# A fused block with three norms: norm statistics moved from GpSimd to VectorE, a two-row bias product made 128 rows, and new orders

## The edit

Three things are changed. `row_parts` and the operations that make the base of the first norm's power move from GpSimd's list to VectorE's, eight operations becoming six; the powers, the shifts and the upper levels of the tree stay on GpSimd. The bias product of y gets weights and data of 128 rows, of which 126 are zero. The lists of all four engines are put in another order (only the steady loops of GpSimd and VectorE are shown; the lists of ScalarE and TensorE change in the same manner).

```diff
-        ones2r, yb_both = sb("ones2r", [2, P], F32R), sb("yb_both", [2, D], F32R)
+        ones_r, yb_both = sb("ones_r", [P, P], F32R), sb("yb_both", [P, D], F32R)
...
-        bias_in, ones2 = tree_a[0:2, 2, :], tree_a[0:2, 3, 0:P]
-        yb_sum, yb_high = ss[0:2, 0, 0:D], lh[0][0:2, 0, 0:D]
+        bias_in, ones = tree_a[0:2, 2, :], tree_a[:, 3, 0:P]
+        yb_sum, yb_high = ss[:, 0, 0:D], lh[0][:, 0, 0:D]
...
-            def row_parts(c, sums, parts, parts_n, negm, eps):
-                mean_e, dev_e, mean_o, dev_o = (sums[:, :, i] for i in (1, 2, 4, 5))
-                g.tensor_tensor(parts[:, 0, :], mean_e, mean_o, ALU.subtract).then_inc(parts_n, 1)
-                g.tensor_tensor(parts[:, 2, :], dev_e, dev_o, ALU.add).then_inc(parts_n, 1)
...
-                g.tensor_scalar(negm, parts[:, 1, :], -0.5, None, ALU.mult).then_inc(parts_n, 1)
...
-            for s in range(4, N + 2):
+            for s in range(4, N + 3):
-                x_parts(s)
+                add_x(s - 3)
+                norm0_ratio(s - 1)
                 norm0_scale(s)
-                x1_row_parts(s - 2)
                 norm_1_scale(s - 2)
-                add_x(s - 2)
                 tree_top(s - 1)
-                h_row_parts(s - 1)
                 norm_h_scale(s - 1)
-                norm0_ratio(s)
...
-            v.memset(ones2, 1.0).then_inc(ones_set, 1)
+            v.memset(ones[:, :], 0.0).then_inc(zeros_set, 1)
+            v.memset(yb_sum, 0.0).then_inc(zeros_set, 1)
+            dve.wait_ge(zeros_set, 1)
+            v.memset(ones[0:2, :], 1.0).then_inc(ones_set, 1)
...
-            v.tensor_copy(ones2r[:, :], ones2).then_inc(ones_ready, 1)
+            v.tensor_copy(ones_r[:, :], ones[:, :]).then_inc(ones_ready, 1)
...
+            def row_parts(c, sums, sums_n, parts, parts_n, negm, eps):
+                dve.wait_ge(sums_n, 2 * c + 2)
+                mean_e, dev_e, mean_o, dev_o = (sums[:, :, i] for i in (1, 2, 4, 5))
+                v.tensor_tensor(parts[:, 0, :], mean_e, mean_o, ALU.subtract).then_inc(parts_n, 1)
+                v.tensor_tensor(parts[:, 1, :], mean_e, mean_o, ALU.add).then_inc(parts_n, 1)
+                v.scalar_tensor_tensor(out=parts[:, 2, :], in0=dev_e, scalar=D * eps, in1=dev_o,
+                                       op0=ALU.add, op1=ALU.add).then_inc(parts_n, 1)
+                dve.wait_ge(parts_n, 6 * c + 1)
+                v.scalar_tensor_tensor(out=parts[:, 3, :], in0=parts[:, 0, :], scalar=0.25, in1=parts[:, 0, :],
+                                       op0=ALU.mult, op1=ALU.mult).then_inc(parts_n, 1)
+                dve.wait_ge(parts_n, 6 * c + 3)
+                v.tensor_scalar(negm, parts[:, 1, :], -0.5, None, ALU.mult).then_inc(parts_n, 1)
+                dve.wait_ge(parts_n, 6 * c + 4)
+                v.scalar_tensor_tensor(out=parts[:, 4, :], in0=parts[:, 2, :], scalar=1.0 / D, in1=parts[:, 3, :],
+                                       op0=ALU.mult, op1=ALU.add).then_inc(parts_n, 1)
...
+            def x_parts(c):
+                if has(c):
+                    wait(dve, ln0_q, 2 * c)
+                    row_parts(c, sums0, ln0_sums, parts0, ln0_parts, negm0[:, :], 0.0)
+                    dve.wait_ge(ln0_parts, 6 * c + 6)
+                    var = parts0[:, 4, :]
+                    v.tensor_scalar(base0[:, 0, :], var, 1.0 + EPS, EPS * EPS, ALU.mult, ALU.add).then_inc(ln0_base, 1)
+                    v.tensor_scalar(base0[:, 1, :], var, EPS, None, ALU.add).then_inc(ln0_base, 1)
...
             for s in range(5, N + 4):
+                tree_bottom(s - 3)
                 turn_sum(s - 2, 0)
                 hidden_low(s - 4, 1)
                 inner_weight(s - 3)
                 turn_sum(s - 2, 1)
                 inner_shift(s - 3)
+                hidden_low(s - 4, 2)
                 gated(s - 3)
                 fraction(s - 2)
-                hidden_low(s - 4, 2)
                 first_residual(s - 3)
                 hidden_low(s - 4, 3)
                 x1_row_sums(s - 3)
+                x_parts(s - 1)
                 times_sine(s - 2)
+                x1_row_parts(s - 3)
                 times_cosine(s - 2)
...
                 x_sums(s)
                 h_row_sums(s - 2)
+                h_row_parts(s - 2)
                 hidden_low(s - 3, 0)
                 output(s - 4)
-                tree_bottom(s - 2)
...
-                        ins = t_.matmul(b_tok[:, t, :], ones2r[:, :], yb_both[:, :], start=False, stop=True,
+                        ins = t_.matmul(b_tok[:, t, :], ones_r[:, :], yb_both[:, :], start=False, stop=True,
```

More of the change, by code:

```diff
@@ L170, in block_kernel @@
             sem(n) for n in ("head_bias_mm", "head_bias", "hid_bias_mm", "hid_bias"))
-        ones_set, ones_ready, scale_row_ready, phz_scaled = (
-            sem(n) for n in ("ones_set", "ones_ready", "scale_row_ready", "phz_scaled"))
+        zeros_set, ones_set, ones_ready, scale_row_ready, phz_scaled = (
+            sem(n) for n in ("zeros_set", "ones_set", "ones_ready", "scale_row_ready", "phz_scaled"))
         fc_b_loaded, rows_loaded = sem("fc_b_loaded"), sem("rows_loaded")
@@ L336, in norm0_ratio @@
                     g.tensor_tensor(q[:, :], q[:, :], pow0[:, 1, :], ALU.mult).then_inc(ln0_q, 1)
[L338 to L341, removed]
             def norm_h_scale(c):
                 if has(c):
-                    pool.wait_ge(h_parts, 8 * c + 8)
+                    pool.wait_ge(h_parts, 6 * c + 6)
                     wait(pool, hn_ready, 2 * c)
@@ L349, in norm_h_scale @@
                     g.tensor_tensor(shift_h[:, :], negm_h[:, :], pow_h[:, :], ALU.mult).then_inc(h_shift, 1)
[L351 to L354, removed]
             def norm_1_scale(c):
                 if has(c):
-                    pool.wait_ge(x1_parts, 8 * c + 8)
+                    pool.wait_ge(x1_parts, 6 * c + 6)
                     wait(pool, xn2_ready, 2 * c)
@@ L605, in _ @@
             vector_columns()
+            phase_weight_high()
             normalise0(0, 0)
-            phase_weight_high()
+            normalise0(0, 1)
+            x_high(0, 0)
             y_weight_high()
-            normalise0(0, 1)
-            copy_routers()
-            x_high(0, 0)
             x_high(0, 1)
             x_affine(0, 0)
-            gate_weight_high()
[L615 to L622, removed]
+            x_affine(0, 1)
+            hidden_weight_high()
+            round_turns(0, 0)
+            round_turns(0, 1)
+            copy_routers()
+            absolute(0, 0)
+            cosine(0, 0)
+            silu_y(0, 0)
+            sine(0, 0)
+            copy_leaves()
+            absolute(0, 1)
+            gate_weight_high()
             cosine(0, 1)
@@ L627, in _ @@
             gates(0)
-            copy_leaves()
             x_high(1, 0)
+            output_weight_high()
             x_high(1, 1)
+            x_affine(1, 0)
             leaf_weight_high()
-            x_affine(1, 0)
-            hidden_weight_high()
-            output_weight_high()
             x_affine(1, 1)
+            round_turns(1, 0)
             normalise_h(0, 0)
+            round_turns(1, 1)
             normalise_h(0, 1)
-            round_turns(1, 0)
-            round_turns(1, 1)
+            absolute(1)
+            leaf_high(0)
             silu_y(1, 0)
-            leaf_high(0)
-            silu_y(1, 1)
-            absolute(1)
             cosine(1)
             sine(1)
-            normalise0(2)
+            silu_y(1, 1)
+            weighted_residual(1)
             normalise_1(0, 0)
@@ L649, in _ @@
             x2_high(0, 0)
+            x2_high(0, 1)
+            normalise0(2)
             gates(1)
-            x2_high(0, 1)
+            hidden_full(0, 0)
             x_high(2, 0)
-            x_high(2, 1)
-            hidden_full(0, 0)
             hidden_high(0, 0)
@@ L657, in _ @@
             hidden_high(0, 1)
-            weighted_residual(1)
             hidden_full(0, 2)
+            x_high(2, 1)
+            hidden_high(0, 2)
             x_affine(2, 0)
             x_affine(2, 1)
-            hidden_high(0, 2)
+            round_turns(2, 0)
             hidden_full(0, 3)
             normalise_h(1)
-            round_turns(2, 0)
             hidden_high(0, 3)
-            round_turns(2, 1)
             hidden_full(0, 4)
             hidden_high(0, 4)
+            round_turns(2, 1)
@@ L670, in _ @@
+            hidden_full(0, 5)
+            hidden_high(0, 5)
+            absolute(2)
+            cosine(2)
+            silu_y(2, 0)
             leaf_high(1)
-            hidden_full(0, 5)
-            absolute(2)
-            silu_y(2, 0)
+            hidden_full(0, 6)
+            hidden_high(0, 6)
+            sine(2)
+            normalise_1(1)
             silu_y(2, 1)
-            hidden_high(0, 5)
-            cosine(2)
-            sine(2)
+            hidden_full(0, 7)
+            x2_high(1)
@@ L678, in _ @@
+            hidden_high(0, 7)
             normalise0(3)
```

(222 more changed lines are left out.)

41 lines of the change are left out of this document (4 added, 37 removed).

## What the kernel has to compute

```python
def reference(x, ...):
    xn0 = (x - mean(x)) / sqrt(var(x) + eps)            # norm 1 (and, folded into it, a second norm of xn0)
    # branch A
    xa  = norm(xn0) * ln_sc_w + ln_sc_b
    y   = silu(xa @ fc_w + fc_b)                        # "y", with its bias
    s   = norm(scan_of_rotations(xa, phz_w, phz_b, lci)) * ln_in_w + ln_in_b   # norm of h
    x1  = s * y + xn0
    ff  = silu(norm(x1) @ fc1_w + fc1_b) @ fc2_w + fc2_b                       # norm of x1
    # branch B: a soft decision tree of depth 8
    g   = sigmoid((xn0 @ Wq.T) @ routers.T)             # 255 nodes
    leaf_prob = products of g and 1 - g along each path # 256 leaves
    ret = (leaf_prob @ leaf_values) @ Wout_w.T + Wout_b
    return x + (x1 + ff) + ret
```

## Baseline

| | before |
|---|---|
| median of 3 runs | 371.4 us (370.18 to 371.65) |
| profiled execution, its time / its span | 374.29 us / 372.5 us |
| mean granted TensorE clock | 0.972 |
| TensorE matmul busy | 346.3 us (93%), 2191 instructions |
| VectorE busy | 287.9 us (77%), 398 instructions |
| ScalarE busy | 236.4 us (63%), 405 instructions |
| GpSimd busy | 188.0 us (50%), 409 instructions |
| chain that ended last | TensorE 59%, all others under 1% each |

### Profiler output for the unedited kernel

The page is one execution under the profiler, slowest core; times in us unless marked ns, Lnnn a source line. Parts: engine busy times, 40 slices in busy tenths (PEclk is TensorE's granted clock), DMA queues, the critical chain, the costliest instruction groups (busy, mean ns, idle before and its releaser), DMA issues.

```text
span 372.5 us, 6087 instructions
## 1 busy us (share of the span) xinstructions
PE 346.3 (93%) x2191; PEld 305.7 (82%) x2191; DVE 287.9 (77%) x398; ACT 236.4 (63%) x405; POOL 188.0 (50%) x409
## 2 busy tenths in 40 slices
PE   3799768799989997999999999999999999999996
PEld 2479557778878887889898989998998989899895
DVE  3479689999959898679878987899878987773312
ACT  1554586676955674847774777676776746655431
POOL 5500684379988847772566553684373256221000
PEclk9996988899999999899999999999999999999999
DMA  6911000103024001310051003010121012103101
GB/s 212 329 55 56 1 2 2 56 2 56 3 63 106 4 0 58 56 58 0 2 113 34 25 0 59 2 56 2 17 42 57 2 15 44 57 0 59 56 2 56
DMA packets 15813, 16.92 MB, mean 45 GB/s; under 512 B 581, under 2 KB 15463, under 8 KB 15783
## 3 DMA queue, kind: packets, MB, share of 16 engines
q1 hardware_dynamic: 11408, 12.06, 9.7%
q0 software_dynamic: 4320, 4.46, 7.7%
q10 hardware_dynamic: 55, 0.02, 0.0%
HBM read 12.34 MB, written 4.19 MB: 44 GB/s over the span
## 4 chain that ended last, share of the span: by engine, by line
PE 59%; DVE 0%; ACT 0%; issue 0%; DVEq 0%
PE out_ps L1154 24%; PE hid_ps L1154 19%; PE slot_b L1154 10%; PE slot_a L1161 3%; PE slot_b L1198 1%; PE slot_a L1167 1%; PE slot_b L1161 1%; DVE late L942 0%; ACT late L529 0%; DVEq L938 0%
## 5 line engine op out<-in xcount | busy, mean ns | idle before, releaser
L553 ACT ACTIVATE late<-hid_ps,hid_b 128x512 f32<-128x512 f32 x64 | 43.9, 688 | 52.8 <-PE hid_ps L1154 51.6
L1154 PE MATMUL out_ps<-fc_h,hh 128*128 128x256 f32 x256 | 74.3, 290 | 0.2 <-DVE hl L766 0.2
L1154 PE MATMUL out_ps<-fc_l,hh 128*128 128x256 f32 x256 | 72.1, 282 | 0.0
L1154 PE MATMUL out_ps<-fc_h,hl 128*128 128x256 f32 x256 | 71.7, 280 | 0.0
L766 DVE TENSOR_TENSOR hl<-late,hh 128x512 fp32r<-128x512 f32 x64 | 44.1, 693 | 24.6 <-ACT hh L558 24.5
L1154 PE MATMUL hid_ps<-x2h,fc_h 128*128 128x512 f32 x128 | 53.2, 415 | 0.2 <-ACT hh L558 0.2
L1154 PEld LDWEIGHTS out_ps<-fc_h,hh 128*128 128x128 f32 x256 | 48.2, 188 | 4.3 <-DVE late L942 0.9
L1154 PE MATMUL hid_ps<-x2l,fc_h 128*128 128x512 f32 x128 | 51.4, 402 | 0.0
L1154 PE MATMUL hid_ps<-x2h,fc_l 128*128 128x512 f32 x128 | 51.2, 400 | 0.0
L1154 PEld LDWEIGHTS out_ps<-fc_l,hh 128*128 128x128 f32 x256 | 48.2, 188 | 1.3
L1154 PEld LDWEIGHTS out_ps<-fc_h,hl 128*128 128x128 f32 x256 | 48.3, 189 | 0.0
(11 more groups left out here) (173 smaller groups left out, 1005.9 us busy)
## 6 DMA issues: line engine op xcount, KB each, us to landing
x_t<-in_L_attn_x_dram SPq DMA_DIRECT2D x8, 512.0 KB, 3.4
late<-in_L_attn_x_dram POOLq DMA_DIRECT2D x8, 512.0 KB, 5.6
out_dram<-late SPq DMA_DIRECT2D x7, 512.0 KB, 3.0
late<-in_L_attn_fc_w_dram SPq DMA_DIRECT2D x2, 1024.0 KB, 10.7
out_dram<-late SPq DMA_DIRECT2D x2, 256.0 KB, 2.2
late<-in_L_attn_phz_w_dram SPq DMA_DIRECT2D x1, 256.0 KB, 4.3
late<-in_L_attn_fc_w_dram SPq DMA_DIRECT2D x1, 256.0 KB, 7.6
late<-in_L_ffn_Wq_dram SPq DMA_DIRECT2D x1, 256.0 KB, 11.6
```

Of the source, the lines that this page charges most:

```text
L553: a.activation(hid[m % 2], hid_ps[:, m % 2, :], ACT.Silu, bias=hid_b[:, m:m + 1]).then_inc(hid_ready, 1)
L1154: ins = t_.matmul(dst, w, m, start=start and i == 0, stop=stop and i == len(terms) - 1, skip_group_check=True)
```

## Timing with the edit

The edit saved 4.9% of the run time.

The changed kernel took 354.02 us (median of four runs, 352.67 to 355.11) against 371.52 us for the kernel before (median of four, 370.18 to 375.71): a ratio of 0.9509, 95% interval 0.9424 to 0.9594. The profiled span fell from 372.5 to 351.1 us; the profiled execution of the kernel before was 3 us over its median, so that spans lie further apart than medians.

A forecast was written before the change was run, and what follows sets the result against it. It took TensorE to bound the steady part, with VectorE barely fitting: 371.4 - 12.8 (bias product) + 2.5 (steady gain given back) + 2 (early VectorE work) - 1 (shorter first chains) = 362.1, rounded to 362.0 us, range 356.0 to 369.5.

The forecast's parts named there:

- TensorE sets the time in the steady part: Steady part, 212.93 to 252.28 us: TensorE busy all 39.35 us, VectorE 34.26 us, GpSimd 22.53 us.
- the bias product of two rows costs 0.40 us more than its neighbours: TensorE's bias product of y: 128 rows of weights save 0.40 us each, 32 products, 1.6 us per chunk.
- 12.8 us in all if TensorE sets every chunk: Whole kernel: gain from all 32 bias products of y, four per chunk, if TensorE is the limit throughout.
- twenty tiny operations bring VectorE 2.5 to 3 us of work per chunk: Steady chunks: over 20 tiny statistics operations bring VectorE to 37.1 us in a period that wants 37.8 us.
- 2.5 us of the steady chunks' gain is given back: Five steady chunks: VectorE barely fits, so some give back a third of their gain, about 2.5 us.
- 3 us of new VectorE work cost about 2 us in the early stretch: From 60 to 98 us VectorE is already busy 37.19 of 38.00 us; new work there costs about 2 us.
- shorter chains from sums to scales return about 1 us: First chunk: shorter chains from sums to scales give back about 1 us.
- the sign of the whole term: Moving the statistics to VectorE counted as a loss: 2.5 us steady and 2 us early, less 1 us returned.
- The cost that was feared: Early stretch, 60 to 98 us: 3 us of new work on an almost full VectorE costs about 2 us.
- lose 3.5 us net: Statistics moved to VectorE: plus 2.5 us in steady chunks, plus 2 us early, minus 1 us on the first chunk.

## Afterwards

### Why the prediction was wrong

The main cause of the measured gain of 17.5 us (371.5 to 354.0, ratio 0.951) is the move of the statistics off GpSimd. With them alone put back there, the changed kernel took 366.0 us (ratio to the kernel before 0.979), 12 us more; with only the statistics of x1 left on VectorE and the other two put back it took 355.7 us (0.953). So the statistics of x1 carry nearly all of it. The 128-row bias product is the second part: with it alone undone the kernel took 362.2 us (0.970), 8.2 us more. With the old orders and the other two parts it took 360.2 us (0.966), 6.2 us more. The kernel before was 1.5 to 2 us slower beside these three runs than beside the changed kernel, so that by the ratios the three are worth about 10.4, 7.2 and 5.5 us. They lean on each other: without the statistics on VectorE, the 128-row product brought 2.3 us in the new orders (368.3 to 366.0) and 5.4 us in the old ones (373.1 to 367.6); without the 128-row product, the statistics on VectorE brought 6.1 us in the new orders (368.3 to 362.2).

Point by point:

- **That TensorE sets the time in the steady part.** Right. It was busy 39.35 us of 39.35 before and 37.77 of 37.77 after.
- **That the bias product of two rows costs 0.40 us more than its neighbours, 12.8 us in all if TensorE sets every chunk.** The size of one is right: with 128 rows the three starts around it take 0.36 us instead of 0.75, 0.39 us less. The Trainium skill, TensorEngine Tiling (Array Packing), Key Properties, says that a change of the tiling mode drains TensorE; the gaps around the two-row product, and their absence now, agree with that, though no run here shows the mode itself. The sum was too large: it presumed that every chunk pays it back. Undone alone it cost 8.2 us. In the profiled executions the four chunk periods from the fourth to the eighth chunk paid in full, 156.78 - 150.72 = 6.1 us; up to the fourth chunk, where TensorE also waits for others, 16 such products cost 3.0 us instead of 6.2.
- **That twenty tiny operations bring VectorE 2.5 to 3 us of work per chunk, so that 2.5 us of the steady chunks' gain is given back.** The work was smaller and the loss did not come. Six of them take 0.58 us, and VectorE is busy 35.91 us of a chunk after 34.26 before, 1.65 us more; TensorE never waited for it there.
- **That 3 us of new VectorE work cost about 2 us in the early stretch, and shorter chains from sums to scales return about 1 us.** This is the step that failed, and it is where the sign of the whole term was lost. The statistics were costed as work moved to a full engine, and GpSimd's side of the move as idle time that costs nothing. In truth GpSimd's operations were one link of a chain from VectorE's sums over GpSimd, ScalarE and TensorE back to VectorE. With all the statistics put back on GpSimd, a steady chunk of the changed kernel took 39.33 us with no engine full, ScalarE, TensorE and VectorE standing still in turn for 1.74, 0.66 and 3.97 us; with those of x1 back on VectorE it took 37.77 us. In the old orders with the 128-row product, the chain of ten operations from the sums of x1 to its shift took 11.6 us for the third chunk, and TensorE stood still 4.23 us for it; with the statistics on VectorE it took 4.7 us, and that wait was gone. That stretch, between TensorE's transposes of h for the second and the fourth chunk, fell from 77.7 to 69.9 us. The cost that was feared may be there but is small: the second chunk's transpose came 2.0 us later (77.2 to 79.3), in one profiled execution of each. The whole kernel went from 367.6 to 360.2 us, 7.4 us faster, where the forecast had this move lose 3.5 us net.
- **The orders had no term in the sum at all.** This is the second step that failed. Alone, with the old statistics and the two-row product, they brought the kernel to 368.3 us (0.987). With the other two parts present they bring it from 360.2 to 354.0 us; in the spans most of that comes ahead of the second chunk's transpose of h (79.3 to 73.3 us, of which 1.4 us only because it stands one product earlier in TensorE's list). Which exchange of operations does it was not tried. TensorE's mean granted clock went from 0.972 in the profile of the kernel before to 0.981 in that of the changed kernel, which also had it from 60 to 100 us at 0.97 instead of 0.91; how much of the early gain comes by way of the clock was not separated.

The sign of it stood in the page of the kernel before, where ScalarE's operation that applies the norm of x1 stood still 9.0 us in all for GpSimd's shift (the last two numbers of the line), and TensorE then waited for that operation, 4.6 us in two waits (1.77 and 2.78):

```profile
L529 ACT ACTIVATE late<-late,shift,pow 128x256 f32<-128x256 f32 x32 | 16.6, 589 | 9.0 <-POOL shift L362 9.0
```

What made the chain long can be read from its operations. One that takes 0.20 us while VectorE reads PSUM takes 1.2 to 2.6 us while VectorE's operations, scans too, read two SBUF tiles, and, but for the power, ends with one of them. This agrees with the Trainium skill, SBUF — State Buffer, Who interferes with whom: a VectorE instruction with two SBUF inputs contends with a GpSimd instruction that reads SBUF, since its second input comes through the read interface that the two share, and the lock on it is exclusive. By the rows, each step of a dependent chain on GpSimd can thus cost one VectorE operation, about 1.2 us. It can cost more: the last of this chain (2.58 us) lasted through two, and in the changed kernel one GpSimd operation on 128 x 4 elements took 4.13 us, beside four VectorE operations in a row with two SBUF tiles each. That it is the port and nothing else was not isolated by a run.

The size of the wait depends on the orders. With GpSimd's statistics and the 128-row product, the chain from the sums of x1 to its shift took 6.1 us in a steady chunk of the old orders, and the chunk 37.82 us without a wait of TensorE; in the new orders the chain took 7.8 us and the chunk 39.33. Up to the fourth chunk the move back to GpSimd costs 5.9 us of the span in either set of orders; what the new orders lose in the steady part and behind it is why it costs 12 us there and 7.4 in the old ones.

### What to carry to other kernels

Cost a move between engines by the chain that it shortens as well as by the work that it shifts: find who waits for the last operation of the moved piece, and how long its chain takes from input to output, before calling the idle engine free. A chain of tiny dependent operations belongs on the engine that made their input if the other one is held up by that very engine; here 0.6 us on a 95% full VectorE beat 5.8 to 6.9 us for the eight operations on a GpSimd that was idle half of the time. Where several limits lie close together, an undo of each part in the final kernel tells more than the sum of the parts: 5.4 us for one part alone, 8.2 us with the others.

### What the hardware showed that was not expected

- A GpSimd operation on 128 x 4 elements took 0.20 us, or 1.2 to 2.6 us in a chain beside VectorE operations on two SBUF tiles, and once 4.13 us; the power took at least 1.0 us and up to 2.0.
- VectorE starts tiny operations 0.06 to 0.12 us apart, although each lasts 0.15 to 0.17 us and some wait for the one before.
- One 2-row matmul among 128-row ones of the same 256 columns cost 0.39 us more than a 128-row one filled up with zeros.
